# Three of four state tiles summed in PSUM, and the other PSUM banks handed out by the planner

**Profile.** One profiled execution on the slowest core, in us unless ns is written; L12 is line 12 of the kernel. 1 busy time (PEld: TensorE's weight loads), 2 busy tenths in 40 slices (PEclk: granted clock), 3 DMA queues, 4 the chain that ended last, 5 costly groups with the idle time before them and its releaser, 6 DMA issues. The chain is left out here.

```text
span 862.0 us, 10221 instructions; the slowest of 8 cores (855.8 to 862.0 us)
## 1 busy us (share of the span) xinstructions
PE 720.1 (84%) x3028; PEld 440.7 (51%) x3028; DVE 772.8 (90%) x1119; ACT 533.4 (62%) x1084; POOL 483.8 (56%) x357
## 2 busy tenths in 40 slices
PE   0568988778888799899888989898779998999896
PEld 0345536444436466554355565446346765567554
DVE  6797878998989999999989999898999999997863
ACT  2734558688577565895786589477556566632321
POOL 1733402777567866485598667347976567522211
PEclk9999998998998799999999999889999999999999
DMA  8100001100100110001101011000111100000000
GB/s 256 24 0 1 1 2 37 45 29 25 37 27 23 27 37 25 14 25 33 30 13 37 27 32 30 20 27 26 42 34 41 38 25 32 7 13 7 14 12 19
DMA packets 20391, 25.68 MB, mean 30 GB/s; under 512 B 5536, under 2 KB 11552, under 8 KB 20336
## 3 DMA queue, kind: packets, MB, share of 16 engines
q1 hardware_dynamic: 20336, 25.02, 9.6%
HBM read 22.79 MB, written 2.23 MB: 29 GB/s over the span
## 5 line engine op out<-in xcount | busy, mean ns | idle before, releaser
L827 POOL TENSOR_TENSOR state<-du,b_sb 128x1024 f32<-128x1024 f32 x128 | 305.6, 2408 | 132.9 <-PE ps L1201 122.5
L1440 DVE TENSOR_TENSOR_SCAN state<-ps,state 128x512 f32<-128x512 f32 x256 | 301.0, 1203 | 6.3 <-ACT ps L1023 6.1
L1201 PE MATMUL ps<-ident,state 128*128 128x128 f32 x1024 | 168.0, 288 | 67.2 <-ACT kept L1046 47.6
L1023 ACT ACTIVATE ps<-delta,a_neg 128x511 f32<-128x511 f32 x256 | 174.4, 688 | 74.2 <-DVE state L1440 73.3
L1201 PEld LDWEIGHTS ps<-ident,state 128*128 128x128 f32 x1024 | 121.0, 145 | 166.2 <-ACT kept L1046 70.2
L1273 PE MATMUL ps<-wgu,xqT 128*128 128x352 f32 x512 | 176.1, 478 | 6.0 <-DVE tokens L1561 3.1
L1212 PE MATMUL ps<-kept,ident 128*128 128x512 f32 x256 | 140.0, 630 | 0.0
L1273 PEld LDWEIGHTS ps<-wgu,xqT 128*128 128x128 f32 x512 | 94.9, 195 | 71.8 <-issue 38.5
L1046 ACT ACTIVATE kept<-ps,csb 128x512 f32<-128x512 f32 x128 | 87.3, 682 | 50.1 <-PE ps L1201 49.5
L860 POOL TENSOR_TENSOR hq<-hq,h_scale 128x704 f32<-128x704 f32 x32 | 47.5, 1484 | 122.8 <-DVE hq L600 122.7
L1308 PE MATMUL ps<-wd,hqT 128*128 128x256 f32 (+1 forms) x384 | 102.9, 406 | 5.7 <-ACT hqT L1099 5.6
(11 more groups left out here) (149 smaller groups left out, 1019.5 us busy)
## 6 DMA issues: line engine op xcount, KB each, us to landing
b_sb<-b_rows SPq DMA_DIRECT2D x64, 256.0 KB, 3.1
tokens<-in_L_attn_x SPq DMA_DIRECT2D x4, 512.0 KB, 11.6
out<-tokens SPq DMA_DIRECT2D x16, 128.0 KB, 1.7
win<-in_L_attn_w_in SPq DMA_DIRECT2D x1, 1024.0 KB, 10.3
y<-in_L_ffn_w_down SPq DMA_DIRECT2D x1, 704.0 KB, 10.5
delta<-in_L_ffn_w_gate SPq DMA_DIRECT2D x1, 512.0 KB, 3.9
du<-in_L_ffn_w_up SPq DMA_DIRECT2D x1, 512.0 KB, 10.6
wout<-in_L_attn_w_out SPq DMA_DIRECT2D x1, 512.0 KB, 8.2
```

The source lines that it names most:

```text
L827: ins = G.tensor_tensor(state[:, m % NST, of, :], du[:, u % 2, of, :], b_sb[:, m % NB, :].unsqueeze(1).to_broadcast([P, ND // 2, UT]), ALU ...
L1023: A.activation(decay[:, c % NDEC, 1:], delta[:, u % 2, d, 1:], ACT.Exp, scale=a_neg[:, d, n:n + 1])\
L1201: last = T.transpose(bank(TURNED[k % len(TURNED)])[:, d * P:(d + 1) * P], state[:, m % NST, d, k * P:(k + 1) * P], ident[:, :])
L1440: V.tensor_tensor_scan(state[:, m % NST, d, :], decay[:, c % NDEC, :], state[:, m % NST, d, :], 0.0, ALU.mult, ALU.add).then_inc(S["scan_d ...
```

**Starting point.**

- median of 3 runs: 863.65 us (863.26 to 881.17)
- the profiled execution: 863.78 us
- its span, slowest core: 862.0 us (cores 855.8 to 862.0)
- TensorE busy: 720.1 us (84%)
- VectorE busy: 772.8 us (90%)
- ScalarE busy: 533.4 us (62%)
- GpSimd busy: 483.8 us (56%)

**Computes.**

```python
x = L0_attn_x                                        # 16 x 1024 x 256
x = x + 0.5 * ffn(layernorm(x), w_gate, w_up, w_down)
x = x + mixer(layernorm(x), norm_w, w_in, conv_w, conv_b, w_x, w_dt, b_dt, A_log, D, w_out)
x = x + 0.5 * ffn(layernorm(x), w_gate, w_up, w_down)

def ffn(x, w_gate, w_up, w_down):                    # 256 -> 704 -> 256; every input and weight in FP4 blocks of 16
    gate = fp4_linear(x, w_gate); y = fp4_linear(x, w_up)
    return fp4_linear(silu(gate) * y, w_down)

def mixer(x, ...):                                   # 512 channels, 16 states a channel
    xn = x * rsqrt(mean(x * x) + EPS) * norm_w
    x_ssm, x_gate = split(xn @ w_in)
    u = silu(causal_conv4(x_ssm) + conv_b)
    dt_low, B, C = split(u @ w_x)
    delta = softplus(dt_low @ w_dt + 2 * b_dt)
    h[t] = exp(delta[t] * A) * h[t-1] + delta[t] * u[t] * B[t]    # 16 states, A = -exp(A_log)
    y = sum over the states of h * C + u * D
    return (y * silu(x_gate)) @ w_out + x
```

**Patch.** Token tile 1 joins tiles 0 and 2: three of four tiles of every state are copied by ScalarE and summed by TensorE, in banks 3, 4 and 5, and VectorE sums tile 3 alone. The buffers `kept` in SBUF become three, used in turn. Banks 0, 1 and 2 have no fixed use by step any more: turned tiles take bank 2, and each feed-forward or mixer product takes bank 0 or 1 as the planner hands them out when the step is placed; the wait ahead of a product is for whoever read that bank last, and the fixed waits between feed-forward steps go. At the end the last unit's products may take any bank that has come free, as may the first unit's before the scans. `csb` holds C alone, and `summed` has one buffer instead of two, to make room.

```diff
-KEPT = (0, 2)
-MIX_BANK, TURNED, DECAY_BANKS, KEPT_BANKS = 5, (2,), (6, 7), (4, 3)
+KEPT = (0, 1, 2)
+POOL_BANKS, KEPT_BANKS, DECAY_BANKS, NKEPT = (0, 1, 2), (3, 4, 5), (6, 7), 3
+BANKS_FOR = {'turn_h': (2,), 'gate': (0, 1), 'up': (0, 1), 'x_turn': (0, 1), 'h_turn': (0, 1), 'h_turn_rest': (0, 1), 'down': (0, 1), 'turn_in': (0, 1), 'project_in': (0, 1), 'project_x': (0, 1), 'turn_c': (0, 1), 'project_dt': (0, 1), 'skip': (0, 1), 'project_z': (0, 1), 'turn_y': (0, 1), 'project_out': (0, 1)}
...
+def kept_no(m, k):
+
+    return len(KEPT) * m + KEPT.index(k)
+
+
+def kept_use(no):
+
+    return no // len(KEPT), KEPT[no % len(KEPT)]
...
-        step("PE", 434, "h_turn", i, after=[("POOL", "h_step", i, "rescale"), ("ACT", "h_turn_rest", i - 1), ("PE", "down", i - 1, len(DOWN_PIECES) - 1)] +
-             [("DVE", "h_step", i + 1, "silu", CHUNKS - 1)] * (i + 1 < NTILES) + [("ACT", "weight", "down", 0, "place")] * (i == 0))
...
+        step("PE", 434, "h_turn", i, after=[("POOL", "h_step", i, "rescale"), ("PE", "down", i - 1, len(DOWN_PIECES) - 1)] +
+             [("ACT", "weight", "down", 0, "place")] * (i == 0), take=("h_turn", i))
+        step("ACT", 525, "h_turn", i, after=[("PE", "h_turn", i)], leave=("h_turn", i))
...
-                t = UK * m + k - len(TURNED)
-                step("PE", 470, "turn_h", m, k, after=[("DVE", "scan", m, ND - 1), (reader(t % UK), "accumulate", t // UK, t % UK)] +
-                     [("ACT", "skip", 0, ND - 1)] * (t < 0))
-                step(reader(k), 570 if k in KEPT else 663, "accumulate", m, k,
-                     after=[("PE", "turn_h", m, k), ("ACT", "skip", u, ND - 1)] + [("PE", "keep", m - 1, k)] * (k in KEPT))
+                step("PE", 470, "turn_h", m, k, after=[("DVE", "scan", m, ND - 1)] + [("ACT", "skip", u, ND - 1)] * (n == 0), take=("turn_h", m, k))
+                step(reader(k), 570 if k in KEPT else 663, "accumulate", m, k, leave=("turn_h", m, k),
+                     after=[("PE", "turn_h", m, k), ("ACT", "skip", u, ND - 1)] + ([("PE", "keep", *kept_use(kept_no(m, k) - NKEPT))] if k in KEPT else []))
...
+            if banks is not None:
+                if key in takes:
+                    at_hand = [b for b in may_take(takes[key]) if free_at[b] <= starts[key]]
+                    b = max(at_hand, key=lambda b: (b not in POOL_BANKS, free_at[b]))
+                    banks[takes[key]] = b, last_in.get(b)
+                    held[takes[key]], free_at[b] = b, float("inf")
+                left = leaves.get(key) or RELEASES.get(key)
+                if left:
+                    for b in (held.pop(left),) if left in held else RELEASED[key]:
+                        free_at[b], last_in[b] = free[e] + HOP_NS[e, "PE"], key
...
                 def bank_is_free(*use):
 
-                    if uses[use][1]:
-                        t.wait_ge(S["bank_free"], uses[use][1])
+                    if banks[use][1]:
+                        t.wait_ge(*last_read_in(banks[use][1]))
...
-                    T.matmul(bank(KEPT_BANKS[at]), ident[:, :], kept[:, at, :], start=(n == 0), stop=(n == NS - 1))\
+                    T.matmul(bank(KEPT_BANKS[at]), ident[:, :], kept[:, no % NKEPT, :], start=(n == 0), stop=(n == NS - 1))\
                         .then_inc(S["kept_sum"], 1)
...
-                    if CHUNKS * i + chunk:
-
-                        t.wait_ge(S["h_done" if up else "silu_done"], CHUNKS * i + chunk)
-                    if up and i >= 2:
-
-                        t.wait_ge(S["ffn_done"], i - 1)
+                    product = ("up" if up else "gate", i, chunk)
+                    bank_is_free(*product)
...
-                    if i:
-
-                        t.wait_ge(S["hqT_sb"], 2 * i)
-                    if i + 1 < NTILES:
-
-                        t.wait_ge(S["silu_done"], CHUNKS * (i + 2))
+                    bank_is_free("h_turn", i)
```

More of the change, by code:

```diff
@@ L122, in schedule, with step @@
 def schedule():
-    steps, last_of, on_port = {}, {}, set()
-    def step(engine, ns, name, *args, after=(), follows=(), kind=None, lag=0):
+    steps, last_of, on_port, takes, leaves, spare = {}, {}, set(), {}, {}, set()
+    def step(engine, ns, name, *args, after=(), follows=(), kind=None, lag=0, take=None, leave=None):
         key = (engine, name, *args)
@@ L140, in step @@
         steps[key] = (ns, lag, before)
+        if take:
+            takes[key] = take
+        if leave:
+            leaves[key] = leave
     LATER = {"ffn_out", "h_turn", "x_turn", "h_step", "x_step", "project_out", "accumulate", "softplus", "keep_resid",
@@ L208, in schedule, with h_step @@
         x_step("POOL", 621, "rescale", x("subtract"))
[L209 to L213, removed]
+        step("PE", 221, "x_turn", i, after=[("POOL", "x_step", i, "rescale"), ("PE", "gate_up", i - 1, GU_END)] +
+             [("ACT", "weight", "gate", 1, "place")] * (i == 0), take=("x_turn", i))
+        step("ACT", 312, "x_turn", i, after=[("PE", "x_turn", i)], leave=("x_turn", i))
+        def h_step(engine, ns, part, *after, chunk=None, leave=None):
+            step(engine, ns, "h_step", i, part, *(() if chunk is None else (chunk,)), kind=part, after=after, leave=leave)
         for piece, (c, up) in enumerate(GU_PIECES):
-            last = ("up" if up else "silu", c - 1) if c else ("up" if up else "silu", CHUNKS - 1)
-            step("PE", 1185, "gate_up", i, piece, after=[("ACT", "x_turn", i), *[("DVE", "ffn_out", i - 2)] * up, ("DVE", "h_step", i if c else i - 1, *last)] +
+            step("PE", 1185, "gate_up", i, piece, take=("up" if up else "gate", i, c),
+                 follows=[("PE", "h_turn_rest", i - 4)] * (i >= 4), after=[("ACT", "x_turn", i)] +
                  [("ACT", "weight", "up", 1, "place")] * (i == 0))
@@ new lines, in schedule @@
+        step("ACT", 525, "h_turn", i, after=[("PE", "h_turn", i)], leave=("h_turn", i))
+        step("PE", 220, "h_turn_rest", i, follows=[("PE", "h_turn", i)], take=("h_turn_rest", i))
+        step("ACT", 360, "h_turn_rest", i, after=[("PE", "h_turn_rest", i)], follows=[("ACT", "h_turn", i)], leave=("h_turn_rest", i))
+        for piece in range(len(DOWN_PIECES)):
+            step("PE", 1330, "down", i, piece, after=[("ACT", "h_turn_rest", i)], take=None if piece else ("down", i))
+        step("DVE", 340, "ffn_out", i, after=[("PE", "down", i, len(DOWN_PIECES) - 1)], leave=("down", i))
@@ L241, in schedule @@
+        if (which, u) == (FFN2, NU - 1):
+            spare.update((name, i, *c) for name in ("x_turn", "gate", "up", "h_turn", "h_turn_rest", "down")
+                         for c in ([(n,) for n in range(CHUNKS)] if name in ("gate", "up") else [()]))
         if which == FFN2:
             step("SP", 100, "ffn_out", i, after=[("DVE", "ffn_out", i)])
[L246 to L252, removed]
-        for p, (ns, after) in enumerate(parts):
[L254 to L261, removed]
@@ new lines, in schedule, with use @@
+    uses, last_use, reads = {}, {}, {"ACT": 0, "DVE": 0}
+    def use(name, *args, parts, readers, all_banks=False):
+        key, reader = (name, *args), readers[-1][0]
+        reads[reader] += 1
+        uses[key] = (len(uses) + 1, reader, reads[reader])
+        if all_banks:
+            spare.add(key)
+        for p, (ns, after) in enumerate(parts):
+            step("PE", ns, name, *args, p, after=after, follows=[last_use["PE"]] if "PE" in last_use else [("ACT", "weight", "down", 0, "place")],
+                 take=None if p else key)
+            last_use["PE"] = before = ("PE", name, *args, p)
+        for n, (engine, ns) in enumerate(readers):
+            step(engine, ns, name, *args, after=[before], follows=[last_use[engine]] if engine in last_use else (),
+                 leave=key if n == len(readers) - 1 else None)
+            last_use[engine] = before = (engine, name, *args)
@@ L274, in mixer_start @@
         step("POOL", 2300, "keep_resid", u, after=[("ACT", "layer_norm", u, UK - 1)])
-        banks = [MIX_BANK, *TURNED, *DECAY_BANKS] if u == 0 else [MIX_BANK]
-        next_bank = lambda: banks[len(uses) % len(banks)]
         for c in range(KD):
             use("turn_in", u, c, parts=[(485, [("ACT", "rms_norm", u, len(GROUPS[MIX, u]) - 1)])], readers=[("ACT", 606)],
-                bank=next_bank())
+                all_banks=u == 0)
         for d in range(ND):
             use("project_in", u, d, parts=[(1712, [sp(u - 1, 1), ("ACT", "turn_in", u, KD - 1)])], readers=[("ACT", 1200)],
-                bank=next_bank())
+                all_banks=u == 0)
             for j in range(1, TAPS):
@@ L319, in mixer_start @@
                 step("POOL", 250, "first_state", u, g, after=[("ACT", "first_decay", u), ("ACT", "carry", m - NS + group[-1])])
-        if u == 0:
-            banks[:] = [MIX_BANK, *TURNED]
         for d in range(ND):
-            use("skip", u, d, parts=[(940, [])], readers=[("ACT", 480)], bank=next_bank())
+            use("skip", u, d, parts=[(940, [])], readers=[("ACT", 480)])
```

(87 more changed lines are left out.)

135 lines of the change are left out of this document (63 added, 72 removed).

**Outcome.** New time over old: 0.9934, so faster.

The kernel after takes 858.28 us (median of 5; 857.45 to 951.86) against 864.01 us of the kernel before beside it: a ratio of 0.9934, 95% interval 0.9914 to 0.9953, so 5.7 us or 0.7% faster. The profiled execution took 857.45 us, with spans of 853.3 to 855.7 us by core. In some executions two or more cores of a die were granted a clock of 0.95 or less and took longer; the ratios leave out the worst of these, and a time is called undisturbed here where no core was so.

The account below looks back on a forecast made before the run. The prediction took the limit of the 150 to 750 us stage to pass from VectorE at 96% to TensorE at 97%. Only the stage's 4 us counted: 864 - 4 = 860 us, range 842 to 885.

Parts of the forecast that it names:

- The step that VectorE is the limit of the scans, at 96% busy: From 150 to 750 us VectorE sets the pace, busy for 575 of 600 us, against 518 for TensorE.
- The step that VectorE's busy time falls from 575 to 531 us: In the scans VectorE loses 64 sums, 47 us, and gains four bank reads of about 0.7 us each.
- The step that TensorE gains 55 to 70 us of work and part comes back through the clock: In the scans TensorE's 518 us become about 580; a fuller clock gives back 20, leaving 560 us of work.
- The step that TensorE fills 94% of the scans, so that they take 596 us, 4 less than before: From 150 to 750 us, TensorE's 560 us of work at 94% full take 596 us, 4 us less.
- The step that nothing changes after 750 us: After 750 us TensorE is already busy for 100 of 112 us, with few sums left to move.

**Why the prediction came close, and which of its steps were wrong.**

**The main cause of the measured 5.7 us is a shorter tail behind the scans (17.8 us less), where products may take any freed PSUM bank; the scans, where the state sums moved, got 10.9 us longer.** The scans are here the stretch from the first to the last turned state tile, the tail all that follows. By the traces of the slowest cores the tail fell from 90.5 to 72.7 us; the scans themselves grew from 617.1 to 628.0 us and the time ahead of them from 154.4 to 155.0. With the banks handed out, TensorE puts the next tile's gate and up matmuls between the turnings of a feed-forward tile, where it used to wait for ScalarE: 8.58 us a tile in place of 10.53. All traces agree: in the three kernels with the old fixed banks (before, with a sum cut, with pairs added) the tail ran at 0.288 to 0.291 us for each of TensorE's matmuls, in the eight in which the last unit may take freed banks at 0.243 to 0.264. Two of these eight tell it from the state sums and from the sharing of banks 0 and 1: one with two kept tiles as before and handed-out banks had a tail of 62.5 us, and one with three kept tiles and fixed banks, but freed banks open to the last unit, ran its tail at 0.248 us a matmul. But a shorter tail is not yet a faster kernel: with two kept tiles and handed-out banks the scans took 644.8 us, and the kernel, at 865.7 and 866.6 us in two executions, was no faster than before. No run kept the freed banks from the last unit alone, and the fixed waits went together with the fixed banks, so what each is worth is not shown.

**The step that VectorE is the limit of the scans, at 96% busy: half right.** With VectorE's sum of tile 1 cut to 32 columns in the kernel before, its busy time in the scans fell by 26.0 us and the stretch by 10.3 us, the kernel by 0.9% (ratio 0.9909). VectorE lay on the path for some 40% of what was cut. Beside it TensorE was busy for 87% of the stretch, in a fixed order, and its 67.2 us of idle time ahead of turned tiles ended for 47.6 us with ScalarE's copy and for 16.4 with VectorE's sum.

**The step that VectorE's busy time falls from 575 to 531 us: mis-sized.** It fell to 551 between 150 and 750 us. The sums did leave (94.0 to 47.3 us), but other instructions took longer: over the whole kernel those on `xq` and `x_scale` 71.2 us in place of 51.6. Of these, two lines on `xq`, in ns min/median/max, before:

```profile
L599 DVE SCALAR_TENSOR_TENSOR xq<-xm,xq x32: 363/415/1230, 23.8 to 820.0; 128x256 f32<-128x256 f32 x32
L600 DVE SCALAR_TENSOR_TENSOR xq<-xm,xq x32: 357/417/426, 26.6 to 822.0; 128x256 f32<-128x256 f32 x32
```

and after:

```profile
L646 DVE SCALAR_TENSOR_TENSOR xq<-xm,xq x32: 361/419/2553, 23.4 to 821.1; 128x256 f32<-128x256 f32 x32
L647 DVE SCALAR_TENSOR_TENSOR xq<-xm,xq x32: 361/420/2466, 25.0 to 822.5; 128x256 f32<-128x256 f32 x32
```

The medians are the same, the longest are up to six times the median. The timeline after shows such a case:

```profile
304.41 2.36 POOL L894 TENSOR_TENSOR state<-du,b_sb 128x1024 f32<-128x1024 f32 x1
...
304.79 2.02 DVE L643 TENSOR_SCALAR x_scale<-x_abs 128x16 f32<-128x16 f32 x1
```

The second, of 168 ns by its median, began 0.38 us into one of GpSimd's and ended at 306.81, as that one ended at 306.77. All 16 instructions on `xq` and `x_scale` that took over 0.8 us in this trace began while one of GpSimd's was under way, and ended no more than 0.3 us after that one ended. So the busy time of VectorE holds waits for GpSimd. That is what the Trainium skill says in "SBUF — State Buffer", section "SBUF: two separate sides": the two engines share a port pair under an exclusive lock, which for some of VectorE's operations means that whichever engine starts first has the pair for its whole instruction and the other blocks. The trace agrees. No run took these holds away, so what they cost of the end is not shown.

**The step that TensorE gains 55 to 70 us of work and part comes back through the clock: right for this kernel, but not as a rule.** The pairs' group grew by 59.2 us, and the granted clock in the scans rose from 0.96 to 0.99, so that busy time between 150 and 750 us rose by 27 us, to 545 where 560 were forecast. The clock matters to the end: with the third pair cut to 32 columns in the same order, TensorE had 39 us less in that group, the clock went back to 0.96, and the scans took 636.6 us in place of 628.0. This agrees with the Trainium skill, "TensorE: Matmul & The Clock Gate", section "What's actually happening": "the default state is throttled, and activity releases the throttle". But more work alone did not bring the clock: 60 pairs added to the kernel before raised it only from 0.96 to 0.97 and cost 35.6 us, and the second best plan of the kernel after, with all its work, was granted 0.97 in the scans.

**The step that TensorE fills 94% of the scans, so that they take 596 us, 4 less than before: wrong.** TensorE filled 571.5 of 628.0 us, 91%, and the scans grew by 10.9 us. The parts measured alone were -10.3 us for VectorE's relief and +35.6 us for 60 pairs that no plan counts. The planned change cost 10.9, so by estimate order and clock paid for some 14 of the 25 us that the parts make together (60 pairs stand for 64, and ScalarE's copies are in neither part); how much each of the two paid is not separated. Sixty pairs on top of the kernel after cost 46.7 us: its scans have less room than those before had, but some.

**The step that nothing changes after 750 us: wrong, and the step that mattered.** The prediction took TensorE's 100 busy of the last 112 us for a bound. The tail, cut at the last turned tile, was 78.6 of 90.5 us busy, and its fixed waits stood in the diff. The 860 us were close to the 858 measured by luck: this miss of 18 us and the scans' miss of 15 us (4 less forecast, 11 more measured) lay on opposite sides and nearly cancelled.

**What stays open.** The second best plan of the same planner, with all work the same, ran 1.5% slower than the kernel after, by 8.6 us in the scans. That plan was slower than the kernel before. So the faster tail belongs to the change, in every plan that was run, but the gain of the whole kernel needed a good plan of the scans as well. Nor is it settled by one plan of each whether three kept tiles are better than two: two kept tiles with handed-out banks took 865.7 and 866.6 us, about 1% more than the kernel after, less than the difference between its two plans.

**What to carry to other kernels.**

Cut a trace at events of the program (the first and the last turned tile) before comparing stages: fixed times hid that the part changed got slower and the part left aside made the gain. When two engines are both nearly full in a fixed order (87 and 96% here), time the relief alone before counting on it; here 26 us taken from the busier one were worth 10. And where a program plans its own order, time a second plan of the same kernel before a gain below a few per cent is put down to a design.

**What was not expected of the hardware.**

Taking matmul work away made a kernel slower, with every order and wait kept: 39 us less in the pairs' group came with a granted clock in the scans of 0.96 in place of 0.99, and the scans of the slowest core took 8.6 us more, the kernel some 5 us. And VectorE's instructions can be held to 2.5 us where the median is 0.42 us, counted as busy time, so a busy share of 96% says less about VectorE's own work than it seems to.
